# Fusion layer on one core: weight scales placed earlier in the tokenizer, queries and keys drawn from PSUM in sixteen pieces, idle matrix products added

### Which function is being tuned?

```python
x = layer_norm(x, g1, b1)                      # (32, 36, 768)
x = jnp.einsum('bnp,pd->bnd', x, W_mlp) + b_mlp
h = jnp.concatenate([layer_norm(x, g2, b2), txt], axis=1)      # (32, 68, 256)

def attn(x):
    xq = fake_quant(x)                         # one scale for the whole tensor: max|x| / 127
    qkv = xq @ fake_quant(Wqkv).T + bqkv
    q, k, v = split_heads(qkv)
    scores = jnp.einsum('bhqd,bhkd->bhqk', q, k) * scale
    a = jax.nn.softmax(scores + causal, axis=-1)
    out = merge(jnp.einsum('bhqk,bhkd->bhqd', a, v))
    return fake_quant(out) @ fake_quant(Wproj).T + bproj

h = h + attn(layernorm(h))
h = h + ffn(layernorm(h))                      # sigmoid-gated, every intermediate quantised
```

### Which lines change?

- TensorE runs 100 products of no use (`dummies`) ahead of its first work, 44 ahead of the transpose of the activations' maximum and 20 behind it.
- The loads of the projection weights and of the query and key bias are issued before those of the layer norm's parameters and the text. The maxima of the weights are turned at the sixth group of the tokenizer (before: the eighth), and VectorE takes the weight scales, and the statistics of the last groups and of the text, in another order. GpSimd rounds the weights after two groups of `affine` instead of four, and begins scaling the tokenizer's weights only after VectorE's first `rstd`.
- Queries and keys come in 16 pieces of 544 columns in four pairs of PSUM banks. ScalarE writes the f16 high part straight from PSUM, GpSimd takes the bias off it again as f32, and VectorE forms the low part from PSUM and that in one instruction.
- Every second block of values is drawn from PSUM by ScalarE, and GpSimd adds its bias.
- The loads of the tables for the exponential, the square root and the sigmoid are requested ahead of their first use. The steps at which the first four tokens of each image (`tail_...`) and the feed-forward weights are worked on are moved later.

```diff
+        def piece(n):
+            return n // 4 % 2, n // 8, slice(QP * (n % 4), QP * (n % 4 + 1))
+        def qk_bank(n):
+            return ps[:, 2 * (n % 4):2 * (n % 4) + 2, 0:GT]
...
             pool.wait_ge(sem("g1_in"), 16)
+            pool.wait_ge(sem("rstd"), 1)
...
-            for g in range(4):
+            for g in range(2):
                 affine(g)
             pool.wait_ge(sem("w_scale"), 1)
...
+            for n in range(16):
+                which, tile, cols = piece(n)
+                pool.wait_ge(sem("qk_high"), n + 1)
+                if n >= 6:
+                    pool.wait_ge(sem("qk_low"), n - 5)
+                c = 2 * which + tile
+                pool.tensor_scalar(qk32[n % 6], qk[which][0][:, tile, cols], qk_nbias[:, c:c + 1], 1.0, ALU.add,
+                                   ALU.mult).then_inc(sem("qk_bare"), 1)
+            for n in range(8):
+                pool.wait_ge(sem("v_out"), n + 1)
...
             for k in range(STEPS):
                 scale_o(k)
...
+                if k == 1:
+                    tail_tokens(0)
+                if k == 3:
+                    tail_tokens(1)
...
-            for n in range(8):
+            for n in range(16):
...
+                act.activation(qk[which][0][:, tile, cols].rearrange("p (a n) -> p a n", a=2), qk_bank(n),
+                               ACT.Identity, bias=qk_bias[:, c:c + 1],
+                               scale=C["sk" if which else "sq"]).then_inc(sem("qk_high"), 1)
...
+            act.activation(C["spare"], C["one"], ACT.Exp).then_inc(sem("preload"), 1)
...
             rstd(5, Y0, Y0 + 2)
             x_stats(7)
             x_mean(6)
+            x_mean(7)
+            y_stats(2)
+            rstd(6, X0 + 6, X0 + 8)
+            weight_max(0)
             x_stats(8)
...
+            x1_stats(TEXTS[0], TEXTS[0] + 1, 0)
+            rstd(8, Y0 + 2, Y0 + 4)
+            weight_scales()
+            x1_stats(TEXTS[0] + 1, TEXTS[0] + 5, 1)
             y_stats(4)
...
-            weight_scales()
-            rstd(8, Y0 + 4, Y0 + 6)
             rstd(9, L0 + TEXTS[0], L0 + TEXTS[1])
+            rstd(10, Y0 + 4, Y0 + 6)
...
+            for n in range(16):
+                which, tile, cols = piece(n)
+                dve.wait_ge(sem("qk_bare"), n + 1)
+                V.scalar_tensor_tensor(qk[which][1][:, tile, cols].rearrange("p (a n) -> p a n", a=2), qk_bank(n),
+                                       C["sk" if which else "sq"], qk32[n % 6].rearrange("p (a n) -> p a n", a=2),
+                                       ALU.mult, ALU.subtract).then_inc(sem("qk_low"), 1)
...
-            for n in range(8):
+            for n in (0, 2, 4, 6):
                 values_out(n)
...
                     values_out(8 + 2 * k)
-                    values_out(9 + 2 * k)
...
+            def dummies(n):
+                for _ in range(n):
+                    mm(ps[:, 6, 0:P], ident16[:, :], ident16[:, :], start=True, stop=True)
...
+            dummies(100)
             pe.wait_ge(sem("wtok_in"), 48)
...
+                    if g == 6:
+                        pe.wait_ge(sem("w_scale"), 1)
                     tok_T(g + 1)
                 pe.wait_ge(sem("xT"), g + 1)
-                if g == 7:
+                if g == 5:
                     pe.wait_ge(sem("w_max"), 2)
...
-            pe.wait_ge(sem("y_dve"), 1)
+            pe.wait_ge(sem("mv_x1"), NT)
+            dummies(44)
             turn_max("am2", "x1_max", 7)
             pe.wait_ge(sem("wqkvT"), 2)
             pe.wait_ge(sem("wprojT"), 1)
+            dummies(20)
```

More of the change, by code:

```diff
@@ L38 @@
 NG = 9
+QP = 544
 BG = 4
@@ L143, in program @@
         x8T = at(27136, DC * TOK, bf16).rearrange("p (c n) -> p c n", c=DC)
-        qk32 = [at(4352 * k, 1088) for k in range(3)]
+        qk32 = [at(2176 * k, QP) for k in range(6)]
         qk = [[at(36864 + 8704 * (2 * a + b), 2 * TOK, f16).rearrange("p (m n) -> p m n", m=2)
@@ L400, in _ @@
             pool.wait_ge(sem("w_int"), 1)
-            for g in range(4, Y_ACT_DONE):
+            for g in range(2, Y_ACT_DONE):
                 affine(g)
@@ L443, in heads, with tail_tokens @@
                 return v.rearrange("p (k h) -> p k h", h=HEADS)
-            def tail_tokens():
-                pool.wait_ge(sem("qk_low"), 8)
-                for m in (0, 1):
+            def tail_tokens(*ms):
+                pool.wait_ge(sem("qk_low"), 16)
+                for m in ms:
                     for part in (0, 1):
@@ L510, in _ @@
                     bias_h(k)
-                if k == 6:
+                if k == 1:
+                    tail_tokens(0)
+                if k == 3:
+                    tail_tokens(1)
+                if k == 11:
                     tail_scores()
-                if k == 8:
+                if k == 12:
                     tail_sums()
-                if k == 10:
+                if k == 13:
                     tail_mask()
-                if k == 15:
+                if k == 18:
                     tail_total()
-                if k == 16:
+                if k == 19:
                     tail_values()
-                if k == 18:
+                if k == 21:
                     tail_out()
[L523 to L526, removed]
+                if 14 <= k < 18:
+                    ffn_weight(0, k - 14)
+                if 22 <= k < 30 and k % 2 == 0:
+                    ffn_weight(1, (k - 22) // 2)
             pool.wait_ge(sem("io"), 1)
@@ L656, in _, with out_v @@
             act.wait_ge(sem("qk_scale"), 1)
-            for n in range(8):
-                m, half = n // 2, n % 2
-                which, tile = m % 2, m // 2
+            for n in range(16):
+                which, tile, cols = piece(n)
                 act.wait_ge(sem("qk_mm"), n + 1)
[L661 to L670, removed]
+                c = 2 * which + tile
+                act.activation(qk[which][0][:, tile, cols].rearrange("p (a n) -> p a n", a=2), qk_bank(n),
+                               ACT.Identity, bias=qk_bias[:, c:c + 1],
+                               scale=C["sk" if which else "sq"]).then_inc(sem("qk_high"), 1)
+            def out_v(n):
+                act.wait_ge(sem("v_mm"), n + 1)
+                act.activation(vals[0:T, 2 * n:2 * n + 2, :, 0:HD],
+                               ps[0:T, min(n, 7), :].rearrange("p (b h e) -> p b h e", b=2, e=HD), ACT.Copy,
+                               scale=C["sv"][0:T]).then_inc(sem("v_out"), 1)
             def exps(k):
@@ L700, in _ @@
             act.wait_ge(sem("dve_set"), 3)
+            act.activation(C["spare"], C["one"], ACT.Exp).then_inc(sem("preload"), 1)
+            for n in (1, 3, 5, 7):
+                out_v(n)
             for k in range(STEPS + 2):
@@ L703, in _ @@
                     exps(k)
+                if k < 4:
+                    out_v(9 + 2 * k)
                 for u in (0, 1):
@@ L708, in _ @@
                     out_o(k - 2)
-                if k == 4:
+                if k == 9:
                     tail_q()
-                if 5 <= k < 5 + Q0:
-                    tail_kv(k - 5)
-                if k == 17:
+                if 10 <= k < 10 + Q0:
+                    tail_kv(k - 10)
+                if k == 20:
                     act.wait_ge(sem("tail_dve"), 1)
                     act.activation(t_s, t_s, ACT.Exp, scale=C["if2"]).then_inc(sem("tail_p"), 1)
+            act.wait_ge(sem("preload"), 2)
+            act.activation(C["spare"], C["one"], ACT.Sqrt).then_inc(sem("preload"), 1)
             def ffn_wT(n):
@@ L747, in _ @@
                                    scale=rs[:, 3, L0 + t:L0 + t + 1]).then_inc(sem("x2"), 1)
+            act.wait_ge(sem("preload"), 3)
+            act.activation(C["spare"], C["one"], ACT.Sigmoid).then_inc(sem("preload"), 1)
             act.wait_ge(sem("ix2"), 1)
@@ L1014, in scores_scales @@
                 chain(V.tensor_scalar(qk_bias[:, 2:4], qk_bias[:, 2:4], C["f"], None, ALU.mult))
+                chain(V.tensor_scalar(qk_nbias[:, :], qk_bias[:, :], -1.0, None, ALU.mult))
                 V.tensor_tensor(C["sv"], C["sx"], C["sqkv"], ALU.mult).then_inc(sem("qk_scale"), 1)
@@ L1361, in _ @@
             pe.wait_ge(sem("x8T_act"), 4)
-            for n in range(8):
-                m, half = n // 2, n % 2
-                which, tile = m % 2, m // 2
+            for n in range(16):
+                which, tile, cols = piece(n)
                 col = D * which + P * tile
-                if n >= 2:
-                    pe.wait_ge(sem("qk_f32"), n - 1)
-                for a in range(4):
+                if n >= 4:
+                    pe.wait_ge(sem("qk_low"), n - 3)
+                for a in range(2):
                     for c in range(DC):
-                        ins = mm(ps[:, 4 * (n % 2) + a, 0:GT], wqkvT[:, c, col:col + P],
-                                 x8T[:, c, GT * (4 * half + a):GT * (4 * half + a + 1)], start=c == 0,
-                                 stop=c == DC - 1)
```

(21 more changed lines are left out.)

90 lines of the change are left out of this document (46 added, 44 removed).

### What does the profiler show before the change?

One profiled execution on the slowest core, in us unless ns is written; L12 is line 12 of the kernel. 1 busy time (PEld: TensorE's weight loads), 2 busy tenths in 40 slices (PEclk: granted clock), 3 DMA queues, 4 the chain that ended last, 5 costly groups with the idle time before them and its releaser, 6 DMA issues.

```text
span 434.3 us, 7898 instructions
## 1 busy us (share of the span) xinstructions
PE 311.7 (72%) x3045; PEld 255.7 (59%) x3045; DVE 303.8 (70%) x568; ACT 234.3 (54%) x351; POOL 100.5 (23%) x165
## 2 busy tenths in 40 slices
PE   0999407658999999987624999998997000069997
PEld 0588307346778888876304888876885000048886
DVE  6797986796696756665996533348999999944331
ACT  1476564925567676666374233349985498033330
POOL 7423520050227797443002610000000000000000
PEclk9999956997999999999955999999999655559999
DMA  9991052080453444200000000000000000001111
GB/s 210 381 370 37 36 180 65 16 187 4 106 104 69 98 98 102 62 5 0 2 1 0 2 0 0 0 0 0 0 0 0 1 0 0 1 0 50 57 54 48
DMA packets 21476, 25.41 MB, mean 59 GB/s; under 512 B 9105, under 2 KB 18322, under 8 KB 21410
## 3 DMA queue, kind: packets, MB, share of 16 engines
q1 hardware_dynamic: 17698, 24.32, 20.5%
q10 hardware_dynamic: 3712, 0.60, 0.8%
q0 software_dynamic: 32, 0.03, 0.0%
HBM read 12.59 MB, written 4.46 MB: 39 GB/s over the span
## 4 chain that ended last, share of the span: by engine, by line
PE 45%; DVE 39%; ACT 7%; issue 6%; DMA 1%; SPq 1%; POOL 1%; ACTq 0%; POOLq 0%; DVEq 0%
PE ps L1585 11%; PE ps L1559 11%; PE ps L1313 4%; PE ps L1429 4%; PE ps L1418 4%; DVE arena L1244 3%; DVE mxs L1245 3%; DVE arena L1203 3%; DVE mxs L1207 3%; DVE arena L1067 3%; DVE negm L1061 3%; DVE mxs L919 2%; DVE arena L1044 2%; DVE mxs L1212 2%; DVE st L901 2%
## 5 line engine op out<-in xcount | busy, mean ns | idle before, releaser
L1559 PE MATMUL ps<-arena 128*128 (+1 forms) x384 | 89.3, 393 | 2.1 <-ACT arena L756 2.1
L1559 PEld LDWEIGHTS ps<-arena 128*128 128x128 f32 x384 | 72.5, 190 | 18.4 <-ACT arena L756 3.4
L756 ACT ACTIVATE arena<-ps 128x544 f32 (+1 forms) x48 | 29.7, 623 | 39.0 <-PE ps L1559 38.9
L1585 PE MATMUL ps<-arena 128*128 128x256 f32 x204 | 47.0, 395 | 2.8 <-ACT arena L803 2.8
L1278 PE MATMUL ps<-ident,sc 128*128 128x128 f32 x7 | 2.8, 404 | 62.3 <-DVE sc L1247 32.9
L1585 PEld LDWEIGHTS ps<-arena 128*128 128x128 f32 x204 | 40.6, 200 | 9.1 <-ACT arena L803 3.1
L674 ACT ACTIVATE arena<-arena,sc 128x544 f32<-128x544 f32 x32 | 24.0, 749 | 33.3 <-DVE arena L1067 33.3
L1061 DVE TENSOR_REDUCE negm<-ps 128x8 f32<-128x544 f32 x32 | 23.0, 718 | 26.1 <-PE ps L1407 26.1
L1278 PEld LDWEIGHTS ps<-ident,sc 128*128 128x128 f32 x7 | 1.2, 168 | 63.8 <-DVE sc L1247 33.1
L1418 PE MATMUL ps<-ident,arena 128*68 128x128 f32 x256 | 34.0, 277 | 5.2 <-ACT arena L681 5.2
L803 ACT ACTIVATE arena<-arena,sc 128x768 f32<-128x768 f32 x17 | 15.6, 932 | 39.9 <-DVE arena L1254 39.9
(11 more groups left out here) (208 smaller groups left out, 638.5 us busy)
## 6 DMA issues: line engine op xcount, KB each, us to landing
arena<-arena SPq DMA_DIRECT2D x64, 136.0 KB, 2.9
arena<-in_x SPq DMA_DIRECT2D x3, 768.0 KB, 9.9
h<-token_scratch SPq DMA_DIRECT2D x1, 2176.0 KB, 8.4
out<-h SPq DMA_DIRECT2D x17, 128.0 KB, 1.7
arena<-in_txt SPq DMA_DIRECT2D x1, 1024.0 KB, 13.5
token_scratch<-in_txt SPq DMA_DIRECT2D x1, 1024.0 KB, 10.3
arena<-in_L_tok_W_mlp SPq DMA_DIRECT2D x3, 256.0 KB, 5.6
arena<-in_L_attn_Wqkv SPq DMA_DIRECT2D x1, 768.0 KB, 7.2
```

Source lines behind the costliest of these rows:

```text
L756: act.activation(dst[:, 2 * m:2 * m + 2, bass.ds(GT * n, GT)], ps[:, 2 * m:2 * m + 2, 0:GT], ACT.Copy).then_inc(sem(f"{which}_out"), 1)
L1559: ins = mm(ps[:, 2 * m + a, 0:GT], w[:, c, P * (2 * m + a):P * (2 * m + a + 1)], x2T[:, c, bass.ds(GT * n, GT)], start=c == 0, stop=c == D ...
L1585: ins = mm(ps[:, t % 4, 0:D], up[:, c, P * t:P * (t + 1)], downT[:, c, :], start=c == 0, stop=c == MC - 1)
```

### How long did it take before?

| | before |
|---|---|
| median of 3 runs | 436.64 us (435.68 to 438.2) |
| profiled execution, its own time | 436.11 us |
| span of its trace | 434.3 us |
| busy: TensorE, VectorE, ScalarE, GpSimd | 72%, 70%, 54%, 23% |
| chain that ended last | TensorE 45%, VectorE 39%, ScalarE 7% |

### What happened to the run time?

The edit saved 1.3% of the run time.

| | before | after |
|---|---|---|
| time | 436.64 us | 431.12 us (five executions, 428.67 to 433.73) |
| ratio to before, 95% interval | | 0.9865 (0.9824 to 0.9905) |
| profiled execution, its own time | 436.11 us | 433.73 us |
| span of its trace | 434.3 us | 432.0 us |

The kernel became 5.5 us faster, where 12 were forecast; the measured time lies 0.1 us above the range. The profiled execution of after is the slowest of its five, so the two traces differ by 2.3 us only.

A forecast was written before the change was run, and what follows sets the result against it. The prediction took waits on TensorE, then VectorE and ScalarE, then VectorE and TensorE as the bound. 1.5 + 2.5 + 5.9 + 2 - 1 = 10.9 us, with about 1 for table loads 12, gave 424.6 us, range 419 to 431.

The forecast's parts named there:

- tokenizer, quicker first products and closed gap: Tokenizer on TensorE: first products quicker with the engine busy beforehand, 1.5 us; 2.50 us gap closed by earlier weight scales, 2.5 us.
- queries, keys and values: From first query product to first maximum: 16 pieces and four value draws fewer on VectorE start that maximum 5.9 us earlier.
- first four steps, fewer draws: First four attention steps: VectorE loses four more draws of values, 2.7 us, of which 2 are counted as gain.
- tail of the first tokens moved: Attention steps where TensorE is full: the first tokens' tail, moved there, gives about 1 us back.
- table loads: Moved table loads: about 1 us gained.
- The pieces: Queries and keys: four pieces in flight, one leaving about every 0.75 us, 16 taking 12 us, from 74.4 to 88.3.
- a fill of 1.9: Queries and keys: 1.9 us of fill ahead of the 12 us that 16 pieces take.
- The rival: Queries and keys: GpSimd's and VectorE's passes exclude each other, 1.47 us a piece, about 441 us; chance of slower 0.05.

### Why the time fell, and why by less than half of the forecast

**The main cause.** Queries, keys and values in sixteen pieces over three engines made the kernel faster. With that stage alone put into the kernel before, the time fell by 6.1 us, from 437.52 to 431.45 (ratio 0.9875, 0.9823 to 0.9928); the whole change gave 5.5 us, from 436.64 to 431.12 (0.9865, 0.9824 to 0.9905). All other parts together thus gave nothing that the times show: the tokenizer was worth about 1 us where 4 were forecast, the early steps of the attention about nothing where 2 were, the small products of the first tokens (the tail), moved to later steps, cost more than forecast, and what one moved table load gave was lost at the attention's end.

| step of the forecast | forecast, us | measured, us |
|---|---|---|
| tokenizer, quicker first products and closed gap | 4.0 | 0.7 to 1.2 from the weights' landing to the maximum, 0.4 by the times |
| queries, keys and values | 5.9 | 4.35 (4.9 in the stage alone and in four more kernels) |
| first four steps, fewer draws | 2.0 | 0.2 (1.1 in the stage alone, where the clock differs too) |
| tail of the first tokens moved | -1 | -1.8 from the fifth maximum to the last, -1.5 by the times |
| table loads | 1 | sigmoid +1.4, square root about -0.6, exponential 0 |
| end of the attention, lower clock | not in the sum | about -2.2 in the trace of after |
| last 52 us, code not changed | not in the sum | +1.0 by the traces |

**The pieces: direction right, size 1.0 to 1.5 us too large.** The forecast took the slowest engine's 0.75 us for each piece, behind a fill of 1.9. The trace of the changed kernel shows VectorE's passes in groups of four, 2.86 to 2.88 us long, 0.72 each, with a pause of 0.29 to 0.31 behind each group:

```profile
80.17 2.87 DVE L1074 SCALAR_TENSOR_TENSOR arena<-ps,sc,arena 128x544 f16<-128x544 f32 x4 [0.31 <-POOL arena L522]
...
81.01 2.72 PE L1415 MATMUL ps<-arena,wqkvT 128*128 128x272 bf16 x16 [0.45 <-DVE arena L1074]
...
83.33 2.88 DVE L1074 SCALAR_TENSOR_TENSOR arena<-ps,sc,arena 128x544 f16<-128x544 f32 x4 [0.29 <-POOL arena L522]
```

Four pairs of banks are in flight, and one pair's round through TensorE, ScalarE, GpSimd, VectorE and back takes 3.16 us (from 80.17 to 83.33). Each of the four engines waits once in a round for the one ahead of it, VectorE 0.3 us and TensorE 0.45, so none of them is full. So the round sets the pace, 3.16 / 4 = 0.79 us for each piece, and not the slowest engine; no run changed the number of banks in flight to test it. The four passes over a piece take 2.65 us (0.51, 0.72, 0.70 and 0.72); the other 0.5 us pass between the end of one engine's work and the start of the next one's, which the forecast put at nothing. ScalarE's pass took 0.72 us, where 0.62 had been counted. For the same reasons the first low part began 2.6 us behind the first product instead of 1.9 (77.00 against 74.44), so the last ended at 89.4 us (86.50 and 2.88) instead of 88.3. The four draws of values took 2.7 us, as forecast. Then TensorE waited 0.70 us for the transfer that lays the last queries and keys out anew, and VectorE 0.50 for the scores. With those the first maximum came at 92.50 us instead of the 91.0 of the forecast. With the stage alone in the kernel before, VectorE went from the draws to the maximum without a wait, and the maximum followed the first query product by 17.48 us instead of 18.06.

**The rival did not happen.** It held that GpSimd's and VectorE's passes over a piece would exclude each other, 1.47 us for each, and the kernel be slower. Beside GpSimd's 0.70 us passes VectorE took 0.72 us, no more than in its other operations of 544 columns (725 ns). VectorE has one operand in PSUM here and one in SBUF. An operation with both in SBUF, of two columns, did take 0.66 us instead of 0.16 beside GpSimd's passes at 31.64 us (1.33 in the kernel before). The Trainium skill, "SBUF — State Buffer", section "Who interferes with whom", states that "A DVE instruction with at most one SBUF input, outside the 2-port perf modes, does not contend with GpSimd", and that one with two SBUF inputs does; the trace agrees with both, 0.72 us and 0.66.

**The tokenizer: the step that failed most.** The forecast gave 1.5 us for quicker first products and 2.5 us for the gap that the weight scales had made on TensorE, as if its time were the tokenizer's. Both local effects came: the first twelve products took 2.75 us instead of 4.59, and the gap of 2.50 us shrank to 0.88. But the maximum was turned at 64.45 us, before at 64.40. The gap was not a cost of its own. In the trace of before the chain of waits leaves TensorE with the turn of the weights' maxima at 42 us, ahead of the gap, and goes on over VectorE; the products behind the gap are not on it:

```profile
41.74 0.34 PE ps L1306 x3
...
42.11 0.57 DVE sc L872
```

In the trace of after it does not come from TensorE's first products any more, but from the load of the image rows, which lands at 21.24 us:

```profile
8.31 12.91 DMA arena<-in_x
```

With the gap shortened, TensorE waited elsewhere, 1.75 us for normalised rows at 24.96, 0.70 for the weights' maximum, 0.32 for the scales:

```profile
24.96 0.88 PE L1325 MATMUL ps<-ident,arena 128*128 128x128 f32 x6 [1.75 <-ACT arena L592]
```

```profile
42.00:51.00 9.00, 8.12 (x45) 6.78 (x44) 8.47 (x37) 6.92 (x15) 7.10 (x9) 1.00 0.19 45
```

The second is the window 42 to 51 us, the place of the old gap: VectorE (the third pair) is busy for 8.47 of 9 us. From the rows' landing to the maximum's turn it is busy for 39.3 of 43.2 us, in the trace of before for 39.9 of 45.4: the new order left its statistics, scales and maxima nearly as long and took out waits only. With the tokenizer put back as it was, without any idle products and with all else left, the kernel took 431.48 us against 431.12.

What the order gave was partly eaten by later rows. The first large load of image rows landed at 21.24 us, where the kernels without the 100 idle products in front, or with 25 of 512 columns in their place, had it at 18.98 to 19.92. All three kernels with the hundred had it at 20.96 to 21.24, and only these show a packet on the instruction queue q8 in the first 22 us. Undoing the order of the loads left it at 20.96. So the idle products move the rows, by about 1.2 us. That the fetch of their instructions does it, among the transfers on the same DMA engines, fits the packet, and no run separates it further. The Trainium skill, "Runtime: NRT & Kernel Launch", section "Instruction fetch mechanics", states that instructions are refilled in 16 KiB blocks over a DMA queue of the sequencer's own, and calls the cost "mostly hidden"; the packet of 0.02 MB agrees with the first, the later rows here hint at a cost beside full queues. The tokenizer's weights landed 0.76 to 0.95 us later in all seven other traces than in the one of before, also with the stage alone, where their loads are unchanged; why is open.

**The idle products behind the maximum's turn gave nothing in the changed kernel.** They made the transposes of the activations quicker (4.84 us instead of 6.80), but held back their start (67.30 against 66.77), since they themselves took 2.01 us at a clock of 0.58. Then TensorE waited 2.30 us for VectorE. From the turn to the first query product it took 9.99 us, before 10.03, without any idle products 9.85. With 25 idle products of 512 columns in place of the first 100, and the tail at its old steps, the clock was 1.00 behind the turn and it took 8.59 us; why the clock was full there is not settled.

**The first four steps: a load off VectorE that was not on the chain.** Four of eight draws went from VectorE to ScalarE, but the chain of each step had only held one of two, in the third and fourth step the one between the shift of the maxima and the next values' products, and it holds that one still. Four steps took 16.8 us instead of 17.0. In the second of them TensorE had its clock at 0.57, the lower level of 1.2 GHz most of the time:

```profile
96.00:100.00 4.00, 3.91 (x32) 2.98 (x34) 2.07 (x3) 1.45 (x4) 1.17 (x1) 0.57 0.14 34
```

With the stage alone the four steps took 15.9 us: its clock was 1.00 in the same stretch, and the second step took 3.46 us instead of 4.32. The kernel before had its clock at 0.50 to 0.69 in its first two steps (96.8 to 105 us), so its 17.0 us are no measure of the draws either. The third and fourth step, at full clock, took 4.5 us before, after and with the stage alone, so the fewer draws gave nothing there.

**The tail: direction right, too small.** The forecast took 1 us off for small products placed in steps where TensorE is full. Steps 10 to 13 of the attention took 2.2 us longer than before (13.7 instead of 11.5), and steps 5 to 9, which the products had left, only 0.8 us less. With the old places alone put back both took the old times, the steps from the fifth maximum to the last 78.96 us instead of 80.77, and the kernel 429.58 us, 1.5 below the whole change by the medians. The old places lay where VectorE sets the pace and TensorE has room.

**What was not in the sum: the attention's end.** The forecast counted about 1 us for moved table loads and nothing else behind the attention. The sigmoid's load did give 1.4 us, since ScalarE now does it ahead of the wait for the maximum. The square root's load had stood in idle time of ScalarE; ahead of the drains of the feed-forward weights it holds them up. With all idle products left out it cost 0.6 us there, at full clock (3.42 us instead of 2.79, from the first transpose of the feed-forward weights to the turn of the output's maximum). In the trace of after the same stretch took 4.86 us, as TensorE's clock was at 0.50 from 198 to 202 us. That clock had begun to fall ahead of the load (0.69 in 194 to 198), with TensorE as busy (3.11 of 4 us) as in the kernel with the stage alone, which kept 1.00; this made the stretch ahead, from the last maximum to the transposes, 7.76 us long instead of 6.98. Four more kernels with the early load had 4.2 to 4.9 us from the first transpose to the turn, the two kernels without it 2.79 each, at full clock. Whether the early load has a part in the fall, and why the clock falls at all, is not settled.

The 1.0 us in the last 52 was not foreseen either, and is no merit of the changed lines: the last 204 products took 45.91 us instead of 46.98, as the clock was 0.71 over their first 5.6 us, before 0.50 over the first 5.3. The five other kernels with the moved table loads had 45.7 to 45.9 us too, the stage alone 46.71; what makes the clock rise sooner is not known.

### What carries over to other kernels?

When several engines hand a PSUM bank on, work out the bank's round through all of them and divide by the banks in flight; the slowest engine's time is only the lower bound (here 0.79 us for a piece, not 0.72), as the time between one engine's end and the next one's start belongs to the round. Closing a wait of one engine gains little while another engine between the same two points is nearly full, so look whether the chain of waits passes the wait, and add up the other engine's work, before it is counted as a gain. Small filler work belongs into the stretch in which its engine waits for another, and a table load into idle time of ScalarE, not ahead of a drain for which TensorE waits.

### What did the runs show of the hardware?

- Idle products ahead of TensorE's first work can delay data: with 100 of 128 columns the image rows landed at 20.96 to 21.24 us, with none or with 25 of 512 columns at 19.8 to 19.9 (18.98 in the kernel before, whose first weights too landed 0.8 us or more ahead of the others').
- The granted clock decided more than was forecast, and in places that the change did not touch: 24 transposes took 5.02 us instead of 2.95 at the attention's end, and 34 transposes 3.92, 4.84 or 6.80 us behind the maximum's turn. In two of the four traces with the small products moved to late steps the clock fell to 0.50 in the middle of the attention, in one of them for 8 us, after TensorE had been busy for 3.89 of 5 us; in the four with them at the old steps it was 1.00 there.
- GpSimd took an f16 operand of 544 columns to f32 with a bias in 0.70 us, as long as for 512 columns from f32 to f32, and VectorE's pass beside it, with one operand in PSUM, was not slowed (0.72 us).
